# A two-layer linear-attention and expert kernel: the expert multiply moved behind the next mask, and a GpSimd power moved ahead of a list's numbering

## What was changed

Four things differ. In layer 0, the multiply of an expert's step (the two operations of `expert_h`) is issued in the next tile, behind its mask and ahead of its output's multiply or its reciprocal, where it was issued at the end of its own tile; the copy of the slot weights (`keep_weights`) stays. GpSimd's low parts of split weights are issued four tiles later in the second scan. In layer 1, the mean squares and GpSimd's power for q and k stand ahead of the list's first tile (their use ahead of the third). The block marks of the first two tiles get their token numbers on VectorE, in six operations a tile, and GpSimd numbers the other six tiles.

```diff
@@ -536,7 +536,7 @@
                     i = pair.step(s)
                     if s == 2:
                         power(pair)
-                    if s == TT:
+                    if s == TT + 4:
                         split_weights(pair)
                     if i is not None and i + RING - 1 < E0:
                         gather_tokens(i + RING - 1)
@@ -571,10 +571,9 @@
                 g.tensor_tensor(w_lo[k], wqkv_v[:, k, :], w_hi[k], ALU.subtract).then_inc(s_wl, 1)
             ln_power(3)
 
-            for c in range(TT):
-                if c == 5:
-                    pool.wait_ge(s_qms, 1)
-                    g.tensor_tensor(pw[:], ss[:], neg_half[:], ALU.pow).then_inc(s_qpw, 1)
+            pool.wait_ge(s_qms, 1)
+            g.tensor_tensor(pw[:], ss[:], neg_half[:], ALU.pow).then_inc(s_qpw, 1)
+            for c in range(2, TT):
                 pool.wait_ge(s_hot, c + 1)
                 g.tensor_tensor(block_hot[c % 2], block_hot[c % 2],
                                 token_f[:, c:c + 1].unsqueeze(2).broadcast_to([P, TOP1, BLOCKS]), ALU.mult).then_inc(s_number, 1)
@@ -952,7 +951,8 @@
 
             for c in range(TT):
                 pe.wait_ge(s_hot, c + 1)
-                pe.wait_ge(s_number, c + 1)
+                if c >= 2:
+                    pe.wait_ge(s_number, c - 1)
                 for k in range(TOP1):
                     last = mm(bank[5][:, 0:BLOCKS], row_hot[:, c % 2, k, :], block_hot[c % 2][:, k, :],
                               start=c == 0 and k == 0, stop=c == TT - 1 and k == TOP1 - 1)
@@ -1514,15 +1514,21 @@
                     i = pair.step(s)
                     if i is not None and i >= 2:
                         expert_y(i - 2)
+                    if i is not None and i < E0:
+                        keep_weights(i)
+
+                def expert_late(s):
+
+                    i = pair.step(s)
                     if i is not None and 1 <= i <= E0:
                         expert_h(i - 1)
-                    if i is not None and i < E0:
-                        keep_weights(i)
 
                 mask(0)
                 for c in range(TT):
                     if c < TT - 1:
                         mask(c + 1)
+                    if c:
+                        expert_late(c - 1)
                     dve.wait_ge(s_out, pair.at(16, c + 1))
                     V.tensor_tensor(ok[:, c, :], OUT[:, 0:P], ker[:, c, 2, :], ALU.mult).then_inc(s_okD, 1)
                     expert_back(c)
@@ -1531,6 +1537,7 @@
                     if c == 1 and not pair.first:
                         root_mean_square(pair.at(TT, 0), slice(0, 16))
 
+                expert_late(TT - 1)
                 dve.wait_ge(s_okD, pair.at(8, 8))
                 slots = ok[:].rearrange("p c (h m) -> p (c h) m", h=2)
                 link(V.tensor_reduce(mx[:], slots, AX, ALU.max))
@@ -1584,6 +1591,8 @@
                 for c in range(TT):
                     if c < TT - 1:
                         mask(9 + c)
+                    if c:
+                        expert_late(TT + c - 1)
                     if not pair.last:
                         reciprocal_z(c)
                     elif c >= 4:
@@ -1599,6 +1608,7 @@
                     expert_back(8 + c)
                     if pair.first and c < TT - 2:
                         mark(c + 2)
+                expert_late(2 * TT - 1)
                 if pair.first:
                     dve.wait_ge(s_list0, TT)
                     link(V.scalar_tensor_tensor(empty[0:HC], GU[0:HC, 0:P], 0.0, spare[0:HC], ALU.is_equal, ALU.mult))
@@ -1707,10 +1717,10 @@
             link(V.scalar_tensor_tensor(row_at, block_at[:, :, 0:TOP1], -float(P), top[:, :, 0:TOP1], ALU.mult, ALU.add))
             link(V.tensor_scalar(row_at, row_at, -1.0, None, ALU.add))
             for c in range(TT):
-                if c == 4:
+                if c == 0:
                     dve.wait_ge(s_qkve, TT)
                     V.tensor_scalar(ss[:], ss[:], 1.0 / D, EPS_RMS, ALU.mult, ALU.add).then_inc(s_qms, 1)
-                if c == 7:
+                if c == 2:
                     dve.wait_ge(s_qpw, 1)
                     pqk = pw[:].rearrange("p (c a) -> p a c", a=2)
                     V.tensor_scalar(rs[:, 0:TT], pqk[:, 0, :], 0.5, None, ALU.mult)
@@ -1719,8 +1729,14 @@
                     dve.wait_ge(s_list, c - 1)
                 V.tensor_tensor(row_hot[:, c % 2, :, :], upto128[:].unsqueeze(1).broadcast_to([P, TOP1, P]),
                                 wide(row_at[:, c, :], P), ALU.is_equal)
-                V.tensor_tensor(block_hot[c % 2], upto128[:, 0:BLOCKS].unsqueeze(1).broadcast_to([P, TOP1, BLOCKS]),
-                                wide(block_at[:, c, 0:TOP1], BLOCKS), ALU.is_equal).then_inc(s_hot, 1)
+                if c < 2:
+                    for k in range(TOP1):
+                        last = V.tensor_scalar(block_hot[c][:, k, :], upto128[:, 0:BLOCKS], block_at[:, c, k:k + 1], token_f[:, c:c + 1],
+                                               ALU.is_equal, ALU.mult)
+                    last.then_inc(s_hot, 1)
+                else:
+                    V.tensor_tensor(block_hot[c % 2], upto128[:, 0:BLOCKS].unsqueeze(1).broadcast_to([P, TOP1, BLOCKS]),
+                                    wide(block_at[:, c, 0:TOP1], BLOCKS), ALU.is_equal).then_inc(s_hot, 1)
             link(V.tensor_scalar(more[:, 0:4, :].rearrange("p a b -> p (a b)"), upto, block_of[:, 0:1], None, ALU.is_le))
             V.tensor_reduce(rsum[:, 0:1], more[:, 0:4, :].rearrange("p a b -> p (a b)"), AX, ALU.add).then_inc(s_eid, 1)
             dve.wait_ge(s_list, TT)
```

## The computation

```python
# layer 0: attention with 64 slots a head (16 heads, here 8 pairs) and 64 experts, top 8
z = cumlogsumexp(s); g = exp(z_before - z); p = exp(s - z)
hk = hk * g + k p;   ok = q hk;   pv = softmax(ok)
hv = hv * g + p v;   o = pv hv                      # two scans over the tokens
attn = (rms(o) * w * silu(x @ Wg)) @ Wo
h = silu(x @ w13_e[:128].T) * (x @ w13_e[128:].T)   # an expert
moe = sum_e combine[:, e] * (h @ w2_e.T)

# layer 1: a cumulative attention and 32 experts, top 6
qkv = rms(x) @ w_qkv.T;  q = rms(q);  k = rms(k)
w = exp(k);  y = sigmoid(q) * (cumsum(w * v) / (cumsum(w) + 1e-6))
out = x + u * silu(g) @ w_out.T                     # u, g = y @ w_swiglu.T
moe1 = sum_e combine1[:, e] * ((silu(x @ wg_e) * (x @ wu_e)) @ wd_e)
```

## Baseline

| what | value |
|---|---|
| median of 3 runs | 1071.6 us (1070.92 to 1074.65) |
| the profiled execution, its own time | 1069.8 us |
| its span | 1067.8 us |
| busy share: TensorE, VectorE, ScalarE, GpSimd | 88%, 63%, 37%, 52% |
| chain that ended last: TensorE, VectorE | 70%, 16% of the span |
| TensorE's waits on the mask (L748 for L1510), 170 to 770 us | 14.9 us, 19 times, longest 1.9 us |
| one of them, at 418.26 us | 1.01 us |
| one gate multiply (L1455), mean | 354 ns |
| one reciprocal (L1382), mean | 933 ns |
| VectorE's first mark of layer 1's list (L1720) | starts at 814.97 us |
| first numbered product of that list (L957) | starts at 818.75 us |
| VectorE's rs from that power (L1716) | starts at 831.24 us |
| ScalarE's last exponential of layer 1 (L1265) ends, first copy (L1273) starts | 840.20 us, 840.23 us |

### One profiled run, no edit

The page is one execution under the profiler, slowest core; times in us unless marked ns, Lnnn a source line. Parts: engine busy times, 40 slices in busy tenths (PEclk is TensorE's granted clock), DMA queues, the critical chain, the costliest instruction groups (busy, mean ns, idle before and its releaser), DMA issues.

```text
span 1067.8 us, 16657 instructions
## 1 busy us (share of the span) xinstructions
PE 943.2 (88%) x5540; PEld 811.8 (76%) x5540; DVE 670.6 (63%) x1433; ACT 399.0 (37%) x1135; POOL 557.1 (52%) x462
## 2 busy tenths in 40 slices
PE   3877898999999898999999898998868799999997
PEld 3665786887889697778878796896657688886886
DVE  4868656656655564555556556565476487765697
ACT  2333532522442253335225332521336655553221
POOL 4102450785487178727845871763122776654750
PEclk9999998999999899999999999998968699999999
DMA  5301140663265156406623640633075266685441
GB/s 192 109 1 45 38 97 1 137 164 59 69 152 123 17 135 160 97 24 128 175 34 82 153 104 8 145 61 62 0 275 214 69 179 183 183 143 135 129 128 40
DMA packets 63925, 113.47 MB, mean 106 GB/s; under 512 B 10593, under 2 KB 38753, under 8 KB 63713
## 3 DMA queue, kind: packets, MB, share of 16 engines
q0 software_dynamic: 26624, 45.11, 22.5%
q1 hardware_dynamic: 37216, 67.27, 19.0%
HBM read 84.38 MB, written 27.97 MB: 105 GB/s over the span
## 4 chain that ended last, share of the span: by engine, by line
PE 70%; DVE 16%; issue 4%; ACT 4%; POOL 3%; DMA 3%; DVEq 0%; POOLq 0%
PE bank L641 15%; PE bank L695 7%; PE bank L727 6%; PE bank L703 5%; PE bank L1035 5%; PE bank L748 4%; PE bank L889 3%; PE bank L1048 3%; PE bank L863 3%; DVE pbd L1561 2%; PE bank L866 2%; PE bank L869 2%; PE bank L716 2%; PE bank L790 2%; PE bank L1025 2%
## 5 line engine op out<-in xcount | busy, mean ns | idle before, releaser
L516 POOL DMA_INDIRECT y_sum<-y_sb,idx x128 | 187.3, 1464 | 63.8 <-issue 36.9
L506 POOL DMA_INDIRECT room<-xn_rows,idx x128 | 132.2, 1033 | 56.5 <-issue 33.7
L474 POOL TENSOR_TENSOR wvg_lo<-wvg_sb,wvg_hi 128x1024 fp32r<-128x1024 f32 x8 | 18.9, 2359 | 167.9 <-ACT wvg_hi L1179 146.3
L588 POOL DMA_INDIRECT xn<-xn_rows,row_of x80 | 84.7, 1058 | 35.5 <-PE bank L1025 25.9
L695 PE MATMUL bank<-xgT,room 128*128 128x192 f32 x512 | 96.0, 332 | 0.0
L695 PEld LDWEIGHTS bank<-xgT,room 128*128 128x128 f32 x512 | 89.4, 195 | 5.4
L1510 DVE TENSOR_TENSOR masked<-bank,causal 128x256 f32<-128x256 f32 x128 | 53.6, 419 | 60.5 <-PE bank L748 60.2
L1470 DVE TENSOR_SCALAR y_sb<-bank,slot_w 96x256 f32<-96x256 f32 x128 | 55.8, 475 | 54.0 <-PE bank L703 50.5
L1176 ACT ACTIVATE th<-bank 128x512 f32<-128x512 f32 x32 | 19.1, 598 | 146.6 <-PE bank L641 146.6
L703 PE MATMUL bank<-room,hT_s 128*96 128x256 f32 x256 | 68.3, 391 | 0.0
L1035 PE MATMUL bank<-wres,room 128*128 x320 | 67.0, 333 | 0.3 <-ACT room L1280 0.3
(11 more groups left out here) (297 smaller groups left out, 2556.7 us busy)
## 6 DMA issues: line engine op xcount, KB each, us to landing
room<-in_w SPq DMA_DIRECT2D x64, 384.0 KB, 3.6
wres<-in_w SPq DMA_DIRECT2D x4, 2560.0 KB, 19.9
y_rows<-room SPq DMA_DIRECT2D x48, 128.0 KB, 2.4
wvg_sb<-in_wvg SPq DMA_DIRECT2D x8, 512.0 KB, 3.8
y_rows<-xn SPq DMA_DIRECT2D x32, 128.0 KB, 3.1
wqks_sb<-in_wqks SPq DMA_DIRECT2D x8, 384.0 KB, 4.9
wst<-in_wsw SPq DMA_DIRECT2D x8, 384.0 KB, 3.1
xn_rows<-xn SPq DMA_DIRECT2D x2, 1024.0 KB, 11.9
```

The costliest lines, as they stand in the source:

```text
L506: g.indirect_dma_start(xg[0:HC, n % RING, h, :], None, xn_rows, bass.IndirectOffsetOnAxis(ap=idx[0:HC, 2 * n + h:2 * n + h + 1], axis=0)). ...
L516: g.indirect_dma_start(y_sum, bass.IndirectOffsetOnAxis(ap=idx[0:HC, 2 * n + h:2 * n + h + 1], axis=0), y_sb[0:HC, n % RING, h, :], None, ...
L588: g.indirect_dma_start(bx[:, n % RX, :], None, xn_rows1, bass.IndirectOffsetOnAxis(ap=row_of[:, n:n + 1], axis=0)).then_inc(s_bx[n % RX], 16)
```

## Expected

TensorE was taken to bound layer 0's scans, and the list the start of layer 1's blocks. The terms 4 + 1 - 5 + 2 summed to +2 us, giving 1074 us, between 1066 and 1081.

## Measured

Faster: a run takes 0.53% less time than it did.

| | before | after |
|---|---|---|
| median of 20 runs | 1071.26 us (1066.24 to 1080.02) | 1066.46 us (1061.57 to 1070.67) |
| ratio after to before, 95% interval | | 0.9947 (0.9932 to 0.9962) |
| span of the profiled execution | 1067.8 us | 1065.1 us |
| seven first scans with experts (pairs 2 to 8), sum | 183.6 us | 174.8 us |
| second scans of pairs 1 to 7, sum | 192.5 us | 193.7 us |

What follows compares the result with a forecast made beforehand.

Steps and rivals of the forecast that it cites:

- The later split, called 0: GpSimd's later split of weights in layer 0: frees gathers early, collides with copies later; 0, give or take 3 us.
- The mask waits, -5 us, by the copy's new place: Layer 0: slot-weight copy no longer behind the multiply, so about 5 of 14.9 us of TensorE's mask waits go.
- TensorE loses time only where a mask or a product of VectorE comes late: Layer 0's scans: TensorE bounds the kernel and loses time only where VectorE's mask or product is late; no size given.
- Down products waiting for the multiply, +4 us in first scans, +1 in second: Layer 0, neighbouring tiles: TensorE waits about 0.3 us in first scans, 0.1 in second, 13 times each: +4, +1 us.
- Layer 1, +2 us: Layer 1's start: list read at 840 to 842 against 838.05; ScalarE's earlier exponentials give back little: +2 us.
- The late first mark: Layer 1: VectorE's first mark, started at 814.97 before, now waits for the last evicted value, ending at 820.9 us.
- the 3.5 that were assumed: Layer 1: from the third tile's start, 15 us without the power inside lead to the list read.
- The rival in the prediction: Layer 0: copies cause nearly all long mask waits, later split relieves second scan's start; 10 us go, list free: 1065 us; faster 0.15.

## Afterwards

### Why the prediction was wrong

The main cause of the measured gain is the later split of weights on GpSimd (the subtractions that give their low parts, four tiles further down in the second scan). Alone it took the kernel from 1069.67 to 1063.09 us (ratio 0.9922, 0.9889 to 0.9954), and one tile of delay was enough: 1058.23 against 1069.45 us (ratio 0.9893). The prediction gave this step "0, give or take 3 us". That is the step that failed. The kernel with the whole change came out at 1066.46 us, 5.7 us faster where 2 us slower was forecast. That this is just inside the stated 1066 to 1081 is luck: what layer 0 gave (8.9 us with both its parts alone) was in part eaten by layer 1 (3.1 us slower alone).

- **The later split, called 0.** It was looked at for the gathers that it frees early and for the copies that it would collide with later, and these were set against each other. What counted was what stood behind it in GpSimd's program. GpSimd waited 20 to 33 us at it in each middle stage (138.5 us in six), in five of them with ready gathers and scatters next in line; behind the wait, GpSimd was busy almost without a break into the next first scan. There its copy of eT, right behind its scaling of wo, came 4.7 to 11.6 us into the scan. With the split one tile later it came 1.0 to 2.9 us in, except where the first tile had no step (6.0 us, unchanged) and once at 5.8 (11.6 before), and the first scans fell from 183.6 to 171.9 us. Of these 11.7 us, 1.7 are clock in the very scan where nothing else had changed; about 10 are the split's.
- **The mask waits, -5 us, by the copy's new place.** The size was right (15.4 us went to 9.5), the reason only in part. The moved multiply alone does bring them to 9.5 us, but the kernel was then 4.2 us slower (ratio 1.0039, 1.0013 to 1.0066), and TensorE met late gathered rows instead: 10.3 us of waits against 1.5. Why that came to more than the mask waits had cost is open. And with the copy put ahead of the multiply in its own tile, it met GpSimd's operations all the same (3.18 us) and nothing was gained (ratio 1.0015, 0.9992 to 1.0038).
- **What a wait costs, and which waits there are.** The prediction said that TensorE loses time only where a mask or a product of VectorE comes late, and its sum counted waits at their length. Before, TensorE also waited once for gathered rows (1.50 us). Behind the wait of 1.45 us in the sixth pair the granted clock was near its lower level, 1.2 GHz of 2.4, for most of 4 us and cost 1.7 us more. Three scans lost 5.2 us so before, two behind a mask wait and one behind the wait for rows; after, none did. This term was missing. The Trainium skill (TensorE: Matmul & The Clock Gate, What's actually happening) says that the clock is set by how busy the array has been recently, and that the number of slow products at a kernel's start varies between runs of the same kernel. The trace agrees with the first. A difference like the second is seen here 41 us into the program, in the first pair's scan, which took 17.5 us in four profiled executions and near 20.8 in four others.
- **Down products waiting for the multiply, +4 us in first scans, +1 in second.** The mechanism was right. A down product starts 1.79 us behind its score against 1.57 us, that is 0.22 us and not 0.3 in a plain pair of neighbours; with the multiply moved alone the second scans grew by 0.8 us. With both parts of layer 0 the first scans took 174.4 us, as with the split alone, although their mask waits were 3.7 us shorter (9.5 against 13.2) and their clock lost 1.7 us less, so the later down products took back about what the shorter waits gave. The multiply's move is worth nothing that could be measured once GpSimd is ahead: 8.9 against 8.3 us faster.
- **Layer 1, +2 us.** Right in sign, too small. Layer 1's part alone was 3.1 us slower (ratio 1.0029, 1.0001 to 1.0056), and in the trace the blocks start 34.8 us behind the last product of q, k and v, against 30.3. The late first mark was sized rightly (6 us), but taking the power out of the list gave back 1.9 us (from the third tile's mark to the read, 18.51 to 16.65), not the 3.5 that were assumed. The block marks on VectorE ran beside GpSimd's power without waiting.
- **The rival in the prediction** ("the later split relieves the start of the second scan") named the right lever; its chance, with all else that makes the kernel over 0.5% faster, was 0.15. Its reason was wrong: the second scans got no shorter (192.5 us before and with the split one tile later, 195.1 with the split four tiles later alone), the first scans did. And the list was not free. So its 1065 us is near the measured time by luck.

Two engines are tied together in the copies. VectorE's copy of 2 elements a partition took 0.16 us alone and 1.89 or 3.18 us when GpSimd's scaling of wo and copy of eT ran beside it, and it ended 0.04 and 0.03 us behind the latter. The Trainium skill (SBUF — State Buffer, SBUF: two separate sides) says that VectorE and GpSimd share a pair of ports which one of them holds for its whole instruction while the other, if it needs them too, stands blocked. The trace agrees for this copy.

### What to carry to other kernels

An engine that runs its program in order and idles at a wait is not idle for free: look at what stands behind the wait in its program, and whether that was ready. Put the wait behind the work that is ready, even by one tile (here 11 us of 1069), before you rearrange the engines that wait for it. Taking away one wait while another engine was late showed the next wait here: the moved multiply was 4 us slower alone and made no measured difference with the split moved four tiles.

### What was not expected of the hardware

- With the multiply moved alone, a wait of 3.2 us in the sixth pair's first scan was followed by nearly 6 us at a granted clock of 0.50 in which TensorE was busy nearly throughout: about 3 us lost beside the wait. A wait of 1.45 us in the same pair's scan was followed by half clock in the kernel before, and with the split one tile later a wait of the same 1.45 us was not, nor was one of 1.87 us with the copy of slot weights put ahead of the multiply (mean clock of the scan 1.00 in both). So not every such wait costs it.
- Six multiplies by a comparison on VectorE (128x80 each) took 1.47 us beside GpSimd's power of 3.55 us, no more than the next tile's six (1.47 us), of which the power stood beside only the first 0.6 us, while a copy beside GpSimd's copy was stretched from 0.16 to 1.89 us. GpSimd's power did not hold VectorE up.
